# Half-block node jobs inside the two gather layers, and the last part's row loads on two queues

## The diff under test

The stages `relation_table` and `project` go; their work is done inside the two layers, as one job for each half block of 64 nodes, 98 jobs a layer. Job s has phases; the phase f of it is done by its engine at group 32 + 4s + f of that engine's own loop, behind the group's work (beyond the last group there is no such work). Layer one's phases run from 0 to 6, layer two's from 0 to 12. The projection's two layer norms, gain, offset and biases are computed for 64 nodes at a time, k and v are stored together in `kv`, and k comes back from there into SBUF. In the scatter stage, each group's five row loads of the last part are issued by SyncE (three) and ACT (two). The kernel's diff, cut to its core:

```diff
+HALF = P // 2
+JOBS = 2 * W
+JOB = 2 * SLOTS * SLOTS
+JOB_REACH = 4 * SLOTS
+assert all((2 * w * SLOTS + JOB) * G * W >= (w + 1) * K for w in range(W))
...
-def relation_table(nc, m, t, d, w_all, self_w, bias):
...
+    def job(self, phase):
+        return (self.q - phase) % SLOTS == 0 and self.within(-phase, JOB, JOB + JOBS * SLOTS)
+    def job_at(self, phase):
+        return self.turn(-phase) - JOB // SLOTS
+    def first_job(self, phase):
+        return self.near == JOB + phase and self.fixed()
...
+    def make_index(self, act, x):
+        if x.edge():
+            act.wait_ge(self.s_freed, x.at() + 1)
+            self.nc.scalar.activation(self.index[x.slot()][:, :], self.t["row"][:, bass.ds(x.at() * G, G)], ACT.Copy)\
+                .then_inc(self.s_index, 1)
...
+    def sum_messages(self, pe, x):
+        q, h = x.slot(), x.slot(0, 2)
+        pe.wait_ge(self.s_hot, x.at() + 1)
+        pe.wait_ge(self.s_read, x.at() + 1)
+        pe.wait_ge(self.s_msg[q], x.turn() * (16 * G) + (16 * G + self.at[q]))
+        for j in range(G):
+            last = self.nc.tensor.matmul(self.ps[h][:, j, :], self.msg[q][:, j, :], self.hot[h][:, j, :],
+                                         start=True, stop=True)
+        last.then_inc(self.s_freed, 1)
...
+    def add_sums(self, v, x):
+        w = offsets(self.nc, mybir.EngineType.DVE, self.t["window"], x.at() * G, G)
+        v.wait_ge(self.s_freed, x.at() + SLOTS + 1)
+        for j in range(G):
+            into = self.t["nodes_b"][:, bass.ds(w[j], P)]
+            self.nc.vector.tensor_tensor(into, into, self.ps[x.slot(0, 2)][:, j, :], ALU.add).then_inc(self.s_acc, 1)
+            v.wait_ge(self.s_acc, x.at() * G + j + 1)
+        v.sem_inc(self.s_read, 1)
+    def half_block(self, kind, s, size=HALF):
+        return offsets(self.nc, kind, self.t["order"], s, 1, W * P - size)[0]
+LAYER_MARKS = (0, JOB, GROUPS, JOB + JOBS * SLOTS)
...
+    SELF, SUM, RELU, KEEP, TABLE, OUT = 0, 1, 2, 3, 3, 6
+    COLS = R * D // 2
...
+        with sp.Fori(0, JOBS) as s:
+            o = a.half_block(mybir.EngineType.SP, s)
+            sp.wait_ge(s_out, s * 2 + 2)
+            sp.dma_start(d["xt_next"][bass.ds(o, HALF), :], xo[:, :]).then_inc(s_st, 16)
+        sp.wait_ge(s_st, JOBS * 16)
+    @block.scalar
+    def _(act):
+        def group(x):
+            a.make_index(act, x)
+            if x.edge(-SLOTS):
+                act.wait_ge(s_met, x.at(-SLOTS) + 1)
+                nc.scalar.activation(t["counts"][:, bass.ds(x.at(-SLOTS), 1)], ps_met[x.slot(-SLOTS, 2)][0:W, 0:1],
+                                     ACT.Copy).then_inc(s_counted, 1)
+            if x.job(RELU):
+                s = x.job_at(RELU)
+                act.wait_ge(s_sum, s + 1)
+                if not x.first_job(RELU):
+                    act.wait_ge(s_x, s * 2)
+                    act.wait_ge(s_keep, s)
+                nc.scalar.activation(xts[:, :], summed[:, :], ACT.Relu, bias=bcol[:, :]).then_inc(s_xts, 1)
+            if x.job(OUT):
+                s = x.job_at(OUT)
+                if not x.first_job(OUT):
+                    act.wait_ge(s_st, s * 16)
+                for half in range(2):
+                    act.wait_ge(s_x, s * 2 + (half + 1))
+                    nc.scalar.activation(xo[:, half * COLS:(half + 1) * COLS], ps_x[half][0:HALF, :], ACT.Copy)\
+                        .then_inc(s_out, 1)
+        walk_edges(act, group, LAYER_MARKS, JOB_REACH, SLOTS)
+        act.wait_ge(s_counted, GROUPS)
...
+            if x.job(SELF):
+                s = x.job_at(SELF)
+                if x.first_job(SELF):
+                    pe.wait_ge(s_w, 48)
                 else:
+                    pe.wait_ge(s_sum, s)
+                o = a.half_block(mybir.EngineType.PE, s)
+                nc.tensor.matmul(ps_self[:, 0:HALF], wself[:, :], t["nodes_a"][:, bass.ds(o, HALF)],
+                                 start=True, stop=True).then_inc(s_self, 1)
+            if x.job(TABLE):
+                s = x.job_at(TABLE)
+                pe.wait_ge(s_xts, s + 1)
+                if not x.first_job(TABLE):
+                    pe.wait_ge(s_out, s * 2)
+                for half in range(2):
+                    nc.tensor.matmul(ps_x[half][0:HALF, :], xts[:, :], wrel[:, half * COLS:(half + 1) * COLS],
+                                     start=True, stop=True).then_inc(s_x, 1)
...
+            if x.job(SUM):
+                s = x.job_at(SUM)
+                o = a.half_block(mybir.EngineType.DVE, s)
+                v.wait_ge(s_self, s + 1)
+                if not x.first_job(SUM):
+                    v.wait_ge(s_xts, s)
+                nc.vector.tensor_tensor(summed[:, :], ps_self[:, 0:HALF], t["nodes_b"][:, bass.ds(o, HALF)], ALU.add)\
+                    .then_inc(s_sum, 1)
+            if x.job(KEEP):
+                s = x.job_at(KEEP)
+                o = a.half_block(mybir.EngineType.DVE, s)
+                v.wait_ge(s_sum, s + 1)
+                nc.vector.tensor_copy(t["nodes_b"][:, bass.ds(o, HALF)], zero_rows[:, 0:HALF]).then_inc(s_zero, 1)
+                v.wait_ge(s_xts, s + 1)
+                nc.vector.tensor_copy(t["nodes_a"][:, bass.ds(o, HALF)], xts[:, :]).then_inc(s_keep, 1)
...
+    SELF, SUM, RELU, ROWS, RES, STD1, NORM1, STD2, NORM2, TURN, SCALE, QKV, OUT = range(13)
...
+        def step(s, lo, odd):
+            o = a.half_block(mybir.EngineType.SP, s + 2) if lo < JOBS - 2 else None
+            if lo < JOBS - 2:
+                if lo > -2:
+                    sp.wait_ge(s_y, s + 2)
+                sp.dma_start(xin[:, :], d["xpad"][bass.ds(o, HALF), :]).then_inc(s_in, 16)
+            if -1 <= lo < JOBS - 1:
+                o = a.half_block(mybir.EngineType.SP, s + 1)
+                sp.wait_ge(s_xl, s + 2)
+                sp.dma_start(d["xl"][bass.ds(o, HALF), :], xl[:, :]).then_inc(s_sx, 16)
+            if 0 <= lo < JOBS:
+                o = a.half_block(mybir.EngineType.SP, s)
+                sp.wait_ge(s_out, s + 1)
+                sp.dma_start(d["q"][bass.ds(o, HALF), :], qkv[:, 0:D]).then_inc(s_sq, 16)
+                sp.dma_start(d["kv"][bass.ds(o, HALF), :], qkv[:, D:3 * D]).then_inc(s_sq, 16)
+            if lo >= 2 and not odd:
+                o = a.half_block(mybir.EngineType.SP, s - 2, P)
+                sp.wait_ge(s_sq, s * 32)
+                sp.dma_start(t["nodes_k"][:, bass.ds(o, P)], d["kv"][bass.ds(o, P), 0:D]).then_inc(s_sk, 16)
...
+    @block.scalar
+    def _(act):
+        def group(x):
+            a.make_index(act, x)
+            if x.job(RELU):
+                s = x.job_at(RELU)
+                act.wait_ge(s_sum, s + 1)
+                if not x.first_job(RELU):
+                    act.wait_ge(s_rows, s)
+                nc.scalar.activation(ht[:, :], summed[:, :], ACT.Relu, bias=bcol[:, :]).then_inc(s_ht, 1)
+            if x.job(STD1):
+                s = x.job_at(STD1)
+                act.wait_ge(s_var, s * 2 + 1)
+                nc.scalar.activation(moments[0][:, 1:2], moments[0][:, 1:2], ACT.Sqrt, bias=eps[0:HALF, :])\
+                    .then_inc(s_std, 1)
+            if x.job(STD2):
+                s = x.job_at(STD2)
+                act.wait_ge(s_var, s * 2 + 2)
+                nc.scalar.activation(moments[1][:, 1:2], moments[1][:, 1:2], ACT.Sqrt, bias=eps[0:HALF, :])\
+                    .then_inc(s_std, 1)
+            if x.job(SCALE):
+                s = x.job_at(SCALE)
+                act.wait_ge(s_nt, s + 1)
+                if not x.first_job(SCALE):
+                    act.wait_ge(s_qkv, s)
+                nc.scalar.activation(n1t[:, :], ps_n[:, 0:HALF], ACT.Identity, scale=gain[:, :], bias=offset[:, :])\
+                    .then_inc(s_n1t, 1)
+            if x.job(OUT):
+                s = x.job_at(OUT)
+                act.wait_ge(s_qkv, s + 1)
+                if not x.first_job(OUT):
+                    act.wait_ge(s_sq, s * 32)
+                nc.scalar.activation(qkv[:, :], ps_qkv[0:HALF, 0:3 * D], ACT.Copy).then_inc(s_out, 1)
+        walk_edges(act, group, LAYER_MARKS, JOB_REACH, SLOTS)
...
+            if x.job(SELF):
+                s = x.job_at(SELF)
+                if x.first_job(SELF):
+                    pe.wait_ge(s_w, WEIGHTS)
+                    pe.wait_ge(s_link, 3)
+                else:
+                    pe.wait_ge(s_sum, s)
+                o = a.half_block(mybir.EngineType.PE, s)
+                nc.tensor.matmul(ps_self[:, 0:HALF], wself[:, :], t["nodes_a"][:, bass.ds(o, HALF)],
+                                 start=True, stop=True).then_inc(s_self, 1)
+            if x.job(TURN):
+                s = x.job_at(TURN)
+                if not x.first_job(TURN):
+                    pe.wait_ge(s_n1t, s)
+                ring_index(pe, s_n1, s + 1, a.passed)
+                nc.tensor.transpose(ps_n[:, 0:HALF], n1[:, :], t["ident"][0:HALF, 0:HALF]).then_inc(s_nt, 1)
+            if x.job(ROWS):
+                s = x.job_at(ROWS)
+                if not x.first_job(ROWS):
```

(228 more changed lines are left out.)

370 lines of the change are left out of this document (136 added, 234 removed).

## The computation

```python
def _rgcn_layer(x, W, SW, b, src, dst, rel):
    xt = jnp.einsum('nd,rde->rne', x, W)            # relation table: 8 products of every node
    msg = xt[rel, src]                              # one gathered row for each edge
    agg = jax.ops.segment_sum(msg, dst, num_segments=x.shape[0])
    return jax.nn.relu(agg + x @ SW + b)
x1 = _rgcn_layer(x, w1, sl1, b1, src, dst, rel)
x2 = _rgcn_layer(x1, w2, sl2, b2, src, dst, rel)
xl = _layernorm(x + x2)
n = _layernorm(xl, g1, be1)
q, k, v = n @ Wq + bq, n @ Wk + bk, n @ Wv + bv     # the "projection"
# then scores of every edge (q[src], k[tgt]), softmax by tgt, messages scattered by src,
# x + out @ Wo, a feed-forward block and a last layer norm
```

## The kernel as it stood

| what | value |
|---|---|
| median of 3 runs | 9677.25 us (9672.09 to 9684.93) |
| profiled execution | 9684.84 us, span 9682.8 us |
| mean granted TensorE clock | 0.594 |
| busy in the span: PE / DVE / ACT / GpSimd | 65% / 61% / 24% / 68% |
| GpSimd gathers of layer one, 1664 | 1587.4 us busy, 565.0 us idle before them, mostly issue |
| GpSimd gathers of layer two, 1664 | 1664.7 us busy, 638.3 us idle before them, mostly issue |
| ACT index copies of both layers, 832 | 205 ns each |
| projection's matmuls of 384 columns, each in two instructions | 717 ns an instruction |
| ACT copy of 128x512 floats out of PSUM in the projection | 579 ns |

### Profiler output for the unedited kernel

The page is one execution under the profiler, slowest core; times in us unless marked ns, Lnnn a source line. Parts: engine busy times, 40 slices in busy tenths (PEclk is TensorE's granted clock), DMA queues, the critical chain, the costliest instruction groups (busy, mean ns, idle before and its releaser), DMA issues. The chain is left out here.

```text
span 9682.8 us, 165158 instructions
## 1 busy us (share of the span) xinstructions
PE 6247.9 (65%) x29073; PEld 5255.1 (54%) x29074; DVE 5891.2 (61%) x17342; ACT 2294.6 (24%) x6178; POOL 6563.2 (68%) x6719
## 2 busy tenths in 40 slices
PE   6444444446666666666489888888445666666656
PEld 3444444443545545544288888888435555555555
DVE  4444444444555555555588888888845666666655
ACT  3000000001000000000155555555323333333301
POOL 4777777773777777776077777777467777777700
PEclk7555555557555555555655555555556877878758
DMA  6222222223211111122255555555235666666631
GB/s 178 52 52 52 52 52 52 52 52 139 50 50 50 50 50 50 50 50 51 69 138 135 136 137 136 136 136 135 76 86 133 151 151 149 152 149 149 151 86 32
DMA packets 1021256, 922.76 MB, mean 95 GB/s; under 512 B 207754, under 2 KB 899060, under 8 KB 1021096
## 3 DMA queue, kind: packets, MB, share of 16 engines
q0 software_dynamic: 214496, 443.25, 16.8%
q1 hardware_dynamic: 631951, 345.55, 13.9%
q10 hardware_dynamic: 174720, 133.02, 6.9%
HBM read 732.25 MB, written 191.65 MB: 95 GB/s over the span
## 5 line engine op out<-in xcount | busy, mean ns | idle before, releaser
L729 PE MATMUL stage_ps_agg<-stage_hot,stage_msg 128*128 128x128 f32 x6656 | 1713.5, 439 | 1852.6 <-DMA stage_msg<-xt,stage_index 1138.7
L729 PEld LDWEIGHTS stage_ps_agg<-stage_hot,stage_msg 128*128 128x128 f32 x6656 | 1480.7, 327 | 1983.3 <-DVE stage_hot L794 626.4
L1160 POOL DMA_INDIRECT big<-q,stage_index x1664 | 1598.6, 961 | 757.5 <-issue 461.3
L707 POOL DMA_INDIRECT stage_msg<-xt_next,stage_index x1664 | 1664.7, 1000 | 638.3 <-issue 565.5
L812 DVE TENSOR_TENSOR big<-big,stage_ps_agg 128x128 f32 x3328 | 953.9, 287 | 1875.8 <-PE stage_ps_agg L729 1518.2
L1547 POOL DMA_INDIRECT slots<-big,stage_index x1664 | 1660.5, 998 | 529.4 <-issue 455.1
L707 POOL DMA_INDIRECT stage_msg<-xt,stage_index x1664 | 1587.4, 954 | 565.0 <-issue 471.3
L688 ACT ACTIVATE stage_index<-big 128x4 int32 (+1 forms) x832 | 170.2, 205 | 3999.4 <-PE stage_ps_agg L729 3979.8
L1591 PE MATMUL stage_ps_val<-nodes_a,big 128*128 x3328 | 659.5, 359 | 358.5 <-ACT big L1506 336.6
L1601 PE MATMUL stage_ps_sums<-stage_hot,big 128*128 128x128 f32 x4160 | 777.2, 354 | 175.4 <-DVE big L1719 169.0
L1601 PEld LDWEIGHTS stage_ps_sums<-stage_hot,big 128*128 128x128 f32 x4160 | 715.2, 262 | 222.5 <-DVE big L1719 169.1
(11 more groups left out here) (277 smaller groups left out, 8686.7 us busy)
## 6 DMA issues: line engine op xcount, KB each, us to landing
big<-slots SPq DMA_DIRECT2D x2080, 66.0 KB
big<-in_edge_attr_dram SPq DMA_DIRECT2D x1664, 64.0 KB
stage_trow<-targets ACTq DMA_DIRECT2D x832, 128.0 KB
stage_msg<-xt,stage_index POOLq DMA_INDIRECT x1664
xt_next<-big SPq DMA_DIRECT2D x13, 2048.0 KB, 6.4
stage_msg<-xt_next,stage_index POOLq DMA_INDIRECT x1664
big<-q,stage_index POOLq DMA_INDIRECT x1664
slots<-big,stage_index POOLq DMA_INDIRECT x1664
```

What stands on the lines that cost most here:

```text
L707: pool.indirect_dma_start(msg[q][:, j, :], None, xt, bass.IndirectOffsetOnAxis(ap=index[q][:, j:j + 1], axis=0))\
L729: last = nc.tensor.matmul(ps[h][:, j, :], msg[q][:, j, :], hot[h][:, j, :], start=True, stop=True)
L1160: pool.indirect_dma_start(qrow[q][:, j * D:(j + 1) * D], None, d["q"], bass.IndirectOffsetOnAxis(ap=index[q][:, j:j + 1], axis=0))\
```

## Measured

The kernel now needs 6.9% more time.

The changed kernel takes 10348.33 us (median of 8 runs, 10337.12 to 10360.19) against 9680.37 us (8 runs, 9672.09 to 9688.31): a ratio of 1.069, 95% interval 1.0678 to 1.0701. It is slower by 668 us. The profiled execution has a span of 10348.1 us and a mean granted TensorE clock of 0.596.

What follows compares the result with a forecast made beforehand. The prediction took GpSimd's back-to-back gathers to bound both layers. Its terms: 9677 - 345 (gain) + 750 (layer two) + 350 (layer one) = 10432, predicted as 10430 us, range 9980 to 10700.

Steps and rivals of the forecast that it cites:

- The gain: Node stages hidden in the layers, GpSimd's pauses gone less a returning tail, row loads split: about 345 us saved.
- a tail of 90 us: Jobs still left after the last gather come back as added time, say 90 us in all.
- Layer two: A phase on ACT delays every group: 2.0 us by 390 groups, 780 us, taken as 750 us lost.
- The 9.3 us: Gather of group x+1 can start some 9.3 us after that of x-1 has ended, behind ACT's job step and index.
- Layer one: Only one group in four stalls, behind relu and two copies: 3.6 us by 98 jobs, 350 us lost.
- The way to the other side: ACT's waits end before GpSimd runs out of indices, nothing is given back: about 9330 us; chance of faster 0.14.
- The rival, the load of the jobs: Added matmuls, VectorE steps and small transfers slow the layers; with ACT's steps moved, still above 10200 us; no chance given.

## Afterwards

### Why the prediction was right

**The main cause.** The kernel became slower because ACT writes the index lists of the gathers in the same in-order stream in which it does its part of the node jobs. At group x a job's step on ACT waits for what VectorE or TensorE does at group x-1, and the index of group x+1 stands behind it. GpSimd's gathers, which bound both layers, then run two groups ahead instead of four. The proof is in three runs. The changed kernel with nothing but ACT's steps moved three groups later (one of them by one) took 9270 us, 1078 us less, with every instruction of the jobs still there. Moved by one group it took 9311 us. The kernel before with only such a wait on ACT, and no job at all, took 10311 us against the 9672 us of the kernel before in the same series. In the changed kernel the idle time of GpSimd between its gathers grew by 761 us in layer two and 318 us in layer one.

**The gain (forecast 345 us, measured 371).** The forecast took away GpSimd's two pauses, 125 and 260 us, and put back a tail of 90 us, which leaves 295 us there. The pauses shrank from 132 to 27 us and from 261 to 43 us, 323 us together. The split row loads were put at 50 us and gave 48 us; alone on the kernel before they made it 47 us faster. The forecast gave the 50 us without a sum. What the split takes away is SyncE's issue: before, it issued the part's 260 loads without a wait in 197 of 206 us.

**Layer two (forecast +750 us, measured +675).** The forecast was that the gather of group x+1 starts 9.3 us after that of x-1 has ended, so that two groups take 5.1 + 9.3 us. Four successive groups in the trace of the changed kernel show 9.1, 9.9, 9.5 and 8.7 us, 9.3 on average, and from the 40th group on the mean is 9.25 us. The four gathers of a group, though, take 4.68 us from first start to last end, not 5.1. The 5.1 also holds the 0.30 us behind the fourth gather, which the 9.3 us count already, and some slow gathers, which became fewer: 286 of the 1664 took over 1.05 us before, 23 after the change. (4.68 + 9.3)/2 is 6.99, and the four groups take 27.97 us, 6.99 each. Over the whole layer it is 6.84 us a group, for the 32 groups ahead of the first job do not stall (5.18 us each). This term was right in mechanism and 75 us too large.

**The 9.3 us were right as a sum, its parts were not.** The forecast read 2.9 us from the end of a group's last gather to its matmuls. It took the label "released by the index" on a gather for the start of a group, though that gather stood idle for just the 0.30 us that every gather shows. Where a real pause marks the start of a group, the matmuls begin 1.7 us after the last gather (3606.14 to 3607.86), and in the kernel before as well, if the boundary is put one gather later (3003.40 to 3005.05). The last group of layer two, where no later gather can be mistaken for its own, shows the same in the kernel before: its last gather ends at 4553.88 and its matmuls start at 4555.55.

```profile
4552.94 0.94 POOL L707 DMA_INDIRECT stage_msg<-xt_next,stage_index  x1 [0.30 <-issue]
...
4555.55 2.05 PE L729 MATMUL stage_ps_agg<-stage_hot,stage_msg 128*128 128x128 f32 x8 [1.67 <-DMA stage_msg<-xt_next,stage_index]
```

Against that, 0.8 us pass from the end of an index copy to the start of the gather that it releases (3600.65 to 3601.46), for which the forecast names nothing. So one part was 1.2 us too large and another, of 0.8 us, was left out; that the sum still came to 9.3 us was luck. For the kernel before with the wait alone the same way of counting gave 10450 us, and it measured 10311. A released gather there started 6.6 us after the end of the group two before it in layer one, where 7.0 had been counted, and 7.8 us in layer two, where 8.1 had been; the 0.30 us were again counted twice.

**Layer one (forecast +350 us, measured +357).** Only one group in four has a waiting step on ACT there. The forecast was that the gather behind it starts 8.6 us after the gathers of the group two before it have ended, and over the 96 pauses of the layer the mean is 8.66 us. Taking 5.03 us from the 8.6 left 3.6 us a job. But the 5.03 hold only one of the two usual gaps of 0.30 us that lie in the 8.6, so a pause cost 3.3 us, 319 us in all. The other 39 us of the 357 are gathers that took 977 ns instead of 954, which the forecast put at nothing. They did not come from ACT's order: with ACT's steps moved, layer one still took 32 us more than before, all of it in longer gathers. So the close figure of this term is in part luck.

**The way to the other side.** The forecast named a time of about 9330 us if ACT's waits ended before GpSimd ran out of indices. They did not, but that is what the run with ACT's steps moved does: 9270 us, 60 us less because a group of layer two took 5.08 us there and not the 5.22 of before.

**The rival, the load of the jobs.** A second reading would be that the jobs' matmuls, VectorE's steps and small transfers slow the gathers. They cost little. With ACT's steps moved, layer one's gathers took 2126 us against 2094 without any jobs, and layer two's 2112 us against 2171. In the 1000 us from 3000 on, inside layer two, GpSimd issued 767 gathers before, 573 after the change, 623 with the wait alone, 779 with ACT's steps one group later and 793 with the full move.

### What to carry to other kernels

Work moved into a loop's idle engines was nearly free here once it no longer held up the instructions that feed the engine that sets the pace. Before placing a step on an in-order engine, note at which group of the others the step before it runs. An engine that prefetches n groups ahead keeps all of that lead only if at group x it waits for nothing later than group x-n. So its part of a job goes n groups later in its own loop than the step that it waits for, and the others' parts can stay where they are. The price of getting it wrong is found by the lead that is left. Add up the time from the first gather of one group until the index that is released by that group lets a gather start, and divide it by the number of groups in flight; if that is longer than the time of a group's gathers, the loop slows. Here two groups took 4.7 + 9.3 us, 7.0 each against 5.2, and a third group in flight was worth 1037 us; the fourth gave 41 more.

### What was not expected of the hardware

- From the end of ACT's index copy to the start of the indirect gather that waits for it pass about 0.8 us (3600.65 to 3601.46, 3606.36 to 3607.17, 3615.23 to 3616.03), whereas gathers that wait for nothing follow each other after 0.30 us.
- A gather of 128 rows of 512 bytes can be used about 2.6 us after its start (3605.20 to 3607.86), 1.7 us of it after the issue. The Trainium skill, "DMA: Bandwidth & Descriptors", Anatomy of one DMA, puts a DMA started by GpSimd at about 2.0 us and its bytes over 436 GB/s; for 64 KB that is an estimate of 2.15 us. The trace shows some half a microsecond more, with the matmul's start in it.
- The split of the row loads also raised TensorE's granted clock in the last part, from 0.50 to 0.70 (0.72 in the changed kernel), between the levels of 1.2 and 2.4 GHz; the same 520 matmul instructions were busy 129.5 us before and 102.9 us behind the split. Where ten of them take 2.50 us in both, groups follow each other by 3.2 to 4.4 us before (9300.46, 9304.40, 9307.57, 9311.95) and by 2.9 to 3.2 us behind the split (9300.61, 9303.50, 9306.73), so the split works without the faster clock too; how much the clock added was not measured apart. The Trainium skill, "DMA: Bandwidth & Descriptors", Issuing engines are not separate DMA queues, says that issuing from several engines saves only the sequencer's time, usually small beside the DMA. Here that time did set the pace: SyncE took 197 us to issue the 260 loads, and the DMA engines were busy for a share of 0.38.
- In layer two a gather's issue took 1000 ns on average before and 965 ns with ACT's steps moved, although more ran beside it; in layer one it went the other way, from 954 to 973 ns. What lengthens some of them (286 of 1664 over 1.05 us before, where most take 0.94) was not tested.
